# Expert weights in place early and new orders for every engine in a two-stage attention and mixture-of-experts kernel

**Profile.** One profiled execution on the slowest core, in us unless ns is written; L12 is line 12 of the kernel. 1 busy time (PEld: TensorE's weight loads), 2 busy tenths in 40 slices (PEclk: granted clock), 3 DMA queues, 4 the chain that ended last, 5 costly groups with the idle time before them and its releaser, 6 DMA issues.

```text
span 205.0 us, 3664 instructions
## 1 busy us (share of the span) xinstructions
PE 176.5 (86%) x1252; PEld 126.9 (62%) x1252; DVE 116.9 (57%) x292; ACT 114.5 (56%) x230; POOL 74.6 (36%) x123
## 2 busy tenths in 40 slices
PE   6648986599989897966858999999999999999994
PEld 5325964456535463433324566553699999899993
DVE  2488597388844999938637879871022345222122
ACT  4951344178678433743326857798666529574630
POOL 2334608067988887954309412421000010000000
PEclk9999999799999999995799999999999999999999
DMA  5931123422990023336150000000000000100000
GB/s 166 293 119 49 28 90 116 129 91 63 367 333 8 0 83 96 118 95 250 43 156 24 0 5 0 0 3 0 3 0 0 3 0 2 30 0 3 0 0 26
DMA packets 9874, 14.30 MB, mean 70 GB/s; under 512 B 1232, under 2 KB 5976, under 8 KB 9592
## 3 DMA queue, kind: packets, MB, share of 16 engines
q1 hardware_dynamic: 9152, 13.71, 20.3%
q10 hardware_dynamic: 704, 0.36, 0.8%
HBM read 10.66 MB, written 3.67 MB: 70 GB/s over the span
## 4 chain that ended last, share of the span: by engine, by line
PE 52%; DVE 16%; DMA 13%; ACT 7%; issue 5%; POOL 3%; SPq 1%; ACTq 1%; DVEq 0%; POOLq 0%
PE s L784 31%; PE avp L784 13%; DVE negmax L598 6%; PE misc L784 5%; DMA q_place_cc<-low 4%; DMA k_rows<-low 3%; DVE q_op L656 3%; DMA k_rows_self<-low 3%; DVE own_part L639 2%; DMA k_self<-k_rows_self 2%; DMA w_sb<-w_dram 2%; ACT probs L508 2%; ACT q_op L490 2%; DVE low L618 1%; PE misc L831 1%
## 5 line engine op out<-in xcount | busy, mean ns | idle before, releaser
L598 DVE TENSOR_REDUCE negmax<-s 128x1 f32<-128x512 f32 (+1 forms) x96 | 61.1, 684 | 18.7 <-PE s L784 18.6
L498 ACT ACTIVATE probs<-s 128x512 f32<-128x512 f32 x96 | 53.5, 594 | 30.9 <-PE s L784 30.0
L386 POOL TENSOR_SCALAR q_op<-negmaxT,col 8x256 fp32r<-8x256 f32 x64 | 30.1, 481 | 28.6 <-ACT negmaxT L486 28.6
L784 PE MATMUL s<-k_cross,q_op 128*128 128x512 f32 x64 | 26.9, 458 | 8.3 <-DVE negmax L598 4.3
L508 ACT ACTIVATE probs<-s,col 128x256 f32<-128x256 f32 x64 | 24.8, 484 | 13.5 <-PE s L784 10.9
L784 PE MATMUL s<-q_op,k_cross 128*128 128x512 f32 x64 | 27.0, 453 | 1.9 <-POOL q_op L386 1.4
L784 PEld LDWEIGHTS s<-k_cross,q_op 128*128 128x128 f32 x64 | 12.2, 197 | 16.8 <-issue 10.6
L343 POOL TENSOR_TENSOR rstd<-veps,mhalf 128x2 f32<-128x2 f32 (+1 forms) x8 | 6.3, 791 | 37.2 <-DVE veps L577 37.0
L784 PE MATMUL s<-k_self,q_op 128*128 128x256 f32 x64 | 14.9, 345 | 5.7 <-issue 3.9
L784 PEld LDWEIGHTS s<-q_op,k_cross 128*128 128x128 f32 x64 | 11.8, 194 | 11.7 <-ACT probs L498 6.0
L784 PE MATMUL s<-wT_hi,w_hi 128*128 128x256 f32 x64 | 18.9, 295 | 0.0
(11 more groups left out here) (102 smaller groups left out, 254.6 us busy)
## 6 DMA issues: line engine op xcount, KB each, us to landing
w_sb<-w_dram SPq DMA_DIRECT2D x16, 256.0 KB, 6.1
k_cross<-k_rows SPq DMA_DIRECT2D x2, 1024.0 KB, 5.8
k_rows<-part SPq DMA_DIRECT2D x4, 256.0 KB
pw<-proj_dram SPq DMA_DIRECT2D x3, 256.0 KB, 5.6
c_sb<-ctx_in_dram SPq DMA_DIRECT2D x2, 256.0 KB, 7.5
k_self<-k_rows_self SPq DMA_DIRECT2D x1, 512.0 KB, 3.3
k_rows<-low SPq DMA_DIRECT2D x2, 256.0 KB
q_op<-q_rows SPq DMA_DIRECT2D x8, 48.0 KB
```

Source lines behind the costliest of these rows:

```text
L386: nc.gpsimd.tensor_scalar(q_op[0:MAX_ROWS, b, groups[gi], j, :], negmaxT[:, u % 2, L * gi:L * (gi + 1)].bitcast(F32), col[0:MAX_ROWS, MAX_ ...
L498: nc.scalar.activation(probs[:, n % NP_TILES, :], s2[:, n % S2_BANKS, :], ACT.Exp, scale=SCALE).then_inc(probs_ready, 1)
L598: nc.vector.tensor_reduce(dst, scores, AXX, ALU.max, negate=True).then_inc(s1_read, 1)
L784: return nc.tensor.matmul(dst, lhsT, rhs, start=start, stop=stop)
```

**Timings so far.**

- median of 3 runs: 208.04 us (207.4 to 208.13)
- the profiled execution: 206.79 us, its span 205.0 us
- PE busy: 176.5 us (86%)
- DVE, ACT, POOL busy: 116.9, 114.5, 74.6 us
- mean granted TensorE clock: 0.975

**Reference program.**

```python
q = _ln(latents, sa_ln_g, sa_ln_b)
x = latents + _mha(q, q, sa_in_w, sa_in_b, sa_out_w, sa_out_b)
qc = _ln(x, ca_q_ln_g, ca_q_ln_b)
kv = _ln(tokens, ca_kv_ln_g, ca_kv_ln_b)
x = x + _mha(qc, kv, ca_in_w, ca_in_b, ca_out_w, ca_out_b)
# _fuse_moe
h = _ln(x, ln_g, ln_b)
logits = h @ rw.T + rb
vals, idx = jax.lax.top_k(logits, K)
gates = jax.nn.softmax(vals, axis=-1)
h1 = jax.nn.gelu(jnp.einsum('nd,efd->enf', hf, fc1_w) + fc1_b[:, None, :], approximate=False)
eo = jnp.einsum('enf,edf->end', h1, fc2_w) + fc2_b[:, None, :]
gathered = eo[idx_f, jnp.arange(N)[:, None], :]
mixed = (gathered * gates_f[..., None]).sum(axis=1).reshape(x.shape)
return x + mixed
```

**Modification.** All arithmetic and all tile shapes stay. SyncE now issues all of `load_w2` and the first two `load_w1` straight behind the input loads (they stood behind the store and spread of "kc" 0), the stores of "kc" 1 follow those of "kc" 0, and "cc" 1 is the last item it stores. The remaining `load_w1` stand between the stores and spreads of "sc" and "kc", with `cut_w1` moved forward on GpSimd. The order of splits becomes "sq" 0, "sk" 0, "sc" 1, "kc" 0, "kc" 1, "cq" 0, "cc" 1. The statistics of the second context move from unit 2 to the start of the kernel, and its normalization, transposes and projections (`cT`, `kc`, `cv` 1) into units 0 and 1. The calls on TensorE, ScalarE, VectorE and GpSimd are put in a new order throughout. Shown below: the bank order, SyncE, and the parts of GpSimd, VectorE and TensorE around the start and around unit 7; ScalarE's list follows them and is left out.

```diff
-BANKS = """xT.0 sq.0.0 sq.0.1 xT.1 sk.0.0 sc.1 sk.0.1 vs.0 vs.1 cT.0 cv.0 kc.0 m.0 m.1 m.2 oT.0.0.0 oT.0.0.1 m.3 aT.0.0
-op.0.0 yT.0 cq.0.0 cq.0.1 cT.1 oT.0.1.0 cv.1 oT.0.1.1 kc.1 aT.0.1 op.0.1 m.4 yT.1 cc.1 m.5 m.6 m.7 m.8 m.9
-oT.1.0.0 oT.1.0.1 aT.1.0 op.1.0 m.10 wT.0 m.11 rt.0 gT.0 bb.0 oT.1.1.0 oT.1.1.1 aT.1.1 op.1.1 wT.1 rt.1 gT.1
-bb.1"""
-SPLITS = """sq.0.1 sc.1 sk.0.1 kc.0 cq.0.1 kc.1 cc.1"""
+BANKS = """xT.0 sq.0.0 sq.0.1 sk.0.0 sk.0.1 xT.1 vs.0 sc.1 cT.0 vs.1 cv.0 kc.0 m.0 cT.1 kc.1 cv.1 m.1 m.2 oT.0.0.0 oT.0.0.1
+aT.0.0 op.0.0 m.3 yT.0 cq.0.0 cq.0.1 m.4 oT.0.1.0 oT.0.1.1 aT.0.1 op.0.1 m.5 yT.1 cc.1 m.6 m.7 m.8 m.9 oT.1.0.0
+oT.1.0.1 aT.1.0 m.10 op.1.0 wT.0 m.11 rt.0 gT.0 bb.0 oT.1.1.0 oT.1.1.1 aT.1.1 op.1.1 wT.1 rt.1 gT.1 bb.1"""
+SPLITS = """sq.0.1 sk.0.1 sc.1 kc.0 kc.1 cq.0.1 cc.1"""
 NORMS = """x.0 x.1 c.0 c.1 y.0 y.1 w.0 w.1"""
...
-SPREAD = (("cc", 1), ("kc", 0), ("kc", 1), ("sc", 1))
+SPREAD = (("kc", 0), ("kc", 1), ("sc", 1), ("cc", 1))
...
-            set_q(0, 0, 1, 0); set_q(0, 0, 1, 1); set_q(0, 0, 1, 2); set_q(0, 0, 1, 3); store("sc", 1, 0); store("sc", 1, 1)
-            store("sc", 1, 2); store("sc", 1, 3); store("sc", 1, 4); store("sc", 1, 5); spread("sc", 1, 0)
-            spread("sc", 1, 1); spread("sc", 1, 2); spread("sc", 1, 3); spread("sc", 1, 4); store("kc", 0, 0)
-            store("kc", 0, 1); store("kc", 0, 2); spread("kc", 0, 0); load_w2(0); load_w1(0); load_w1(1); load_w2(1)
-            load_w2(2); load_w2(3); load_w2(4); load_w2(5); load_w2(6); load_w2(7); set_q(1, 0, 1, 0); load_w1(2)
-            set_q(1, 0, 1, 1); set_q(1, 0, 1, 2); load_w1(3); set_q(1, 0, 1, 3); store("kc", 1, 0); store("kc", 1, 1)
-            load_w1(4); store("kc", 1, 2); load_w1(5); store("cc", 1, 0); store("cc", 1, 1); spread("kc", 1, 0)
-            store("cc", 1, 2); spread("cc", 1, 0); spread("cc", 1, 1); spread("cc", 1, 2); load_w1(6); spread("cc", 1, 3)
-            load_w1(7)
+            load_w2(0); load_w2(1); load_w2(2); load_w2(3); load_w2(4); load_w2(5); load_w2(6); load_w2(7); load_w1(0)
+            load_w1(1); set_q(0, 0, 1, 0); set_q(0, 0, 1, 1); set_q(0, 0, 1, 2); set_q(0, 0, 1, 3); store("sc", 1, 0)
+            store("sc", 1, 1); store("sc", 1, 2); load_w1(2); store("sc", 1, 3); store("sc", 1, 4); store("sc", 1, 5)
+            load_w1(3); spread("sc", 1, 0); spread("sc", 1, 1); spread("sc", 1, 2); spread("sc", 1, 3); spread("sc", 1, 4)
+            store("kc", 0, 0); store("kc", 0, 1); store("kc", 1, 0); store("kc", 1, 1); store("kc", 0, 2)
+            spread("kc", 0, 0); load_w1(4); load_w1(5); store("kc", 1, 2); spread("kc", 1, 0); load_w1(6); load_w1(7)
...
-            add_self_bias(); first_parts("sq", 0, 1); power("c", 0); norm_context(0, 0); norm_context(0, 1)
-            first_parts("sc", 1); first_parts("sk", 0, 1); first_parts("kc", 0); set_max_rows(0, 0); set_max_rows(0, 1)
-            set_max_rows(0, 2); set_max_rows(0, 3); set_max_rows(1, 0); set_max_rows(1, 1); set_max_rows(1, 2)
-            set_max_rows(1, 3); power("c", 1); set_max_rows(2, 0); set_max_rows(2, 1); zero_max_rows(0, 0)
-            norm_context(1, 0); set_max_rows(2, 2); set_max_rows(2, 3); set_max_rows(3, 0); zero_max_rows(0, 1)
-            power("y", 0); set_max_rows(3, 1); set_max_rows(3, 2); set_max_rows(3, 3); add_cross_bias(0); norm_context(1, 1)
...
+            add_self_bias(); first_parts("sq", 0, 1); power("c", 0); norm_context(0, 0); norm_context(0, 1); power("c", 1)
+            norm_context(1, 1); first_parts("sk", 0, 1); norm_context(1, 0); first_parts("sc", 1); cut_w1(0); cut_w1(1)
+            set_max_rows(0, 0); set_max_rows(0, 1); set_max_rows(0, 2); set_max_rows(0, 3); first_parts("kc", 0)
+            first_parts("kc", 1); set_max_rows(1, 0); set_max_rows(1, 1); set_max_rows(1, 2); set_max_rows(1, 3); cut_w1(2)
+            cut_w1(3); zero_max_rows(0, 0); zero_max_rows(0, 1); set_max_rows(2, 0); set_max_rows(2, 1); set_max_rows(2, 2)
+            cut_w1(4); power("y", 0); add_cross_bias(0); set_max_rows(2, 3); set_max_rows(3, 0); set_max_rows(3, 1)
...
-            norm_latents(0); norm_latents(1); split_direct("sq", 0, 0, 0); split_direct("sq", 0, 0, 1); split("sq", 0, 1)
-            context_stats(0); split_direct("sk", 0, 0, 0); split_direct("sk", 0, 0, 1); maxima(0); maxima(1); maxima(2)
-            maxima(3); maxima(4); maxima(5); split("sc", 1); split("sk", 0, 1); maxima(6); maxima(7); negmax_split(0)
-            maxima(8); maxima(9); maxima(10); maxima(11); maxima(12); maxima(13); maxima(14); maxima(15); maxima(16)
-            negmax_split(1); maxima(17); maxima(18); maxima(19); maxima(20); split("kc", 0); maxima(21); maxima(22)
-            maxima(23); negmax_split(2); context_stats(1); maxima(24); maxima(25); maxima(26); maxima(27); maxima(28)
...
+            norm_latents(0); norm_latents(1); split_direct("sq", 0, 0, 0); context_stats(0); split_direct("sq", 0, 0, 1)
+            context_stats(1); split("sq", 0, 1); split_direct("sk", 0, 0, 0); split_direct("sk", 0, 0, 1); maxima(0)
+            maxima(1); maxima(2); split("sk", 0, 1); maxima(3); maxima(4); maxima(5); maxima(6); maxima(7); negmax_split(0)
+            split("sc", 1); maxima(8); maxima(9); maxima(10); maxima(11); maxima(12); maxima(13); maxima(14); maxima(15)
+            negmax_split(1); split("kc", 0); maxima(16); maxima(17); maxima(18); maxima(19); maxima(20); maxima(21)
+            maxima(22); maxima(23); maxima(24); maxima(25); negmax_split(2); maxima(26); split("kc", 1); maxima(27)
...
-            fill("xT", 0); fill("sq", 0, 0); fill("sq", 0, 1); fill("xT", 1); fill("sk", 0, 0); fill("sc", 1); pass1(0)
-            pass1(1); pass1(2); fill("sk", 0, 1); pass1(3); fill("vs", 0); pass1(4); pass1(5); fill("vs", 1); fill("cT", 0)
-            pass1(6); pass1(7); pass1(8); fill("cv", 0); fill("kc", 0); pass1(9); pass1(10); fill("m", 0); pass1(11)
-            pass1(12); pass1(13); pass1(14); pass2(0); pass1(15); pass2(1); pass2(2); pass1(16); pass1(17); pass2(3)
-            pass1(18); pass2(4); pass1(19); fill("m", 1); pass2(5); pass1(20); pass2(6); pass1(21); times_v(0); times_v(1)
-            pass2(7); pass1(22); pass1(23); pass2(8); pass2(9); times_v(2); times_v(3); pass2(10); pass2(11); pass1(24)
...
-            pass1(44); pass2(32); pass1(45); pass1(46); pass2(33); pass2(34); pass1(47); pass1(48); pass2(35); fill("yT", 1)
-            pass2(36); pass1(49); pass2(37); pass1(50); fill("cc", 1); pass1(51); pass2(38); fill("m", 5); pass2(39)
-            times_v(16); times_v(17); pass1(52); pass1(53); times_v(18); times_v(19); pass2(40); pass1(54); pass1(55)
-            pass2(41); pass1(56); pass2(42); pass1(57); pass2(43); pass1(58); pass2(44); fill("m", 6); pass2(45); pass1(59)
...
+            fill("xT", 0); fill("sq", 0, 0); fill("sq", 0, 1); fill("sk", 0, 0); fill("sk", 0, 1); pass1(0); pass1(1)
+            fill("xT", 1); pass1(2); fill("vs", 0); pass1(3); fill("sc", 1); pass1(4); pass1(5); fill("cT", 0); pass1(6)
+            fill("vs", 1); pass1(7); fill("cv", 0); pass1(8); fill("kc", 0); fill("m", 0); pass1(9); pass1(10)
+            fill("cT", 1); pass1(11); pass1(12); pass1(13); pass2(0); pass1(14); fill("kc", 1); pass1(15); pass2(1)
+            pass2(2); fill("cv", 1); pass2(3); fill("m", 1); pass2(4); pass2(5); times_v(0); times_v(1); pass2(6); pass1(16)
+            pass2(7); pass1(17); pass1(18); pass2(8); pass1(19); pass2(9); times_v(2); times_v(3); pass2(10); pass2(11)
+            pass1(20); pass1(21); pass1(22); pass2(12); pass1(23); pass2(13); pass1(24); pass2(14); pass1(25); pass2(15)
...
+            fill("yT", 0); pass2(21); fill("cq", 0, 0); pass2(22); pass2(23); fill("cq", 0, 1); pass2(24); times_v(10)
+            times_v(11); pass1(32); pass1(33); pass2(25); pass2(26); pass1(34); pass2(27); pass2(28); pass1(35); times_v(12)
+            times_v(13); pass2(29); pass2(30); pass1(36); pass1(37); pass2(31); pass1(38); pass1(39); pass1(40); times_v(14)
+            times_v(15); pass1(41); pass1(42); fill("m", 4); fill("oT", 0, 1, 0); pass1(43); pass1(44); fill("oT", 0, 1, 1)
...
```

More of the change, by code:

```diff
@@ L320, in load_w2 @@
                 sp.dma_start(w2_sb[:, e], w2[:, e]).then_inc(ld_w2, 16)
-            set_q(0, 0, 1, 0); set_q(0, 0, 1, 1); set_q(0, 0, 1, 2); set_q(0, 0, 1, 3); store("sc", 1, 0); store("sc", 1, 1)
-            store("sc", 1, 2); store("sc", 1, 3); store("sc", 1, 4); store("sc", 1, 5); spread("sc", 1, 0)
-            spread("sc", 1, 1); spread("sc", 1, 2); spread("sc", 1, 3); spread("sc", 1, 4); store("kc", 0, 0)
-            store("kc", 0, 1); store("kc", 0, 2); spread("kc", 0, 0); load_w2(0); load_w1(0); load_w1(1); load_w2(1)
-            load_w2(2); load_w2(3); load_w2(4); load_w2(5); load_w2(6); load_w2(7); set_q(1, 0, 1, 0); load_w1(2)
-            set_q(1, 0, 1, 1); set_q(1, 0, 1, 2); load_w1(3); set_q(1, 0, 1, 3); store("kc", 1, 0); store("kc", 1, 1)
-            load_w1(4); store("kc", 1, 2); load_w1(5); store("cc", 1, 0); store("cc", 1, 1); spread("kc", 1, 0)
```

(143 more changed lines are left out.)

7 lines of the change are left out of this document (removed).

**Forecast.** TensorE was taken to bound the kernel, 176.5 of 205.0 us busy, so only its gaps and clock could gain. 14.7 - 7.4 = 7.3 us won, from 208.0 to 200.7 us, between 195 and 207.

**Outcome.** The edit cost 1.9% of the run time.

The changed kernel takes 211.56 us (median of 4 runs, 210.78 to 212.37) against 207.72 us of the kernel before beside it: a ratio of 1.0187, 95% interval 1.0137 to 1.0237. The change is 1.9% slower. The profiled execution took 210.78 us, its span 209.0 us, 4.0 us more than before.

The account below looks back on a forecast made before the run.

Parts of the forecast that it names:

- 14.7 us to be won: TensorE's gaps at two places, outside start and end, plus the lower clock after each: together some 14.7 us winnable.
- 7.4 us given back: Costs of the change: statistics at the start 1.4 us, "sc" wait 2, "cc" wait 2.5, one more clock drop 1.5.
- takes "kc" 1 and nearly all expert weights out of the way of "cc": Before unit 8: batch 1's queries no longer sit behind the "kc" 1 stores, its 1 MB read and three expert loads.
- The sentence on the other side: Strongest contrary case: late "sc" and "cc" leave 3.9 and 6 us gaps, slow clock behind, start delayed: 209 us; slower 0.15.
- The gaps of TensorE: Outside start and end, TensorE's gaps stand in two places, at 34 us and around "cc", both hanging on operands through DRAM.
- the 3.3 us that the prediction gave the queries: Second gap place: after 3.8 us under VectorE's name, TensorE waits 3.3 us for the queries "cc" of batch 1.
- The wait for "sc": Before unit 2: "sc" is split some 2 to 3 us later; of its 10.6 us path a 2 us wait remains.
- The wait for "cc": Before tile 64: "cc" is projected after tile 56 instead of 50, leaving a wait of 2.5 us.
- The statistics at the start: Before the first scores: second-context statistics, 0.87 us, and two operations behind them, about 0.55 us, cost 1.4 us.
- stays as it was: Expert stage: predicted unchanged, with no term in the sum.
- the 3.7 us that the prediction read from the clock: After the two gaps the granted clock is 0.88 over 14 us and 0.83 over 12, about 1.7 and 2.0 us lost.
- the second gap of the kernel before: Around "cc" of batch 1: 3.8 us under VectorE's name, then 3.3 for queries; clock 0.83 over 12 us behind.

**Why the prediction was wrong.**

The forecast was 200.7 us, by a sum of 14.7 us to be won less 7.4 us given back. The change measured 211.56 us against 207.72. In what follows "sc" are the self-attention operands of batch 1, "kc" the keys of cross-attention and "cc" its queries for batch 1, all sent through DRAM; a number behind a name is the batch.

**The main cause.** The changed kernel is slower because two transfers were put on the path of engines that work through one list in order, in the middle of self-attention: a store and a load. The remainder of the cross-attention keys of batch 0 was issued behind 1 MB of parts and took 13.4 us to land. VectorE stood 4.5 us for the one buffer it frees, with the row maxima of unit 3 behind it, and TensorE 4.1 us for these. The loads of experts 4 and 5 were issued behind that landing, and GpSimd stood 6.6 us at the cut of expert 4, with the norm of batch 0 behind it. The two delays ran side by side: the statistics that VectorE makes for this norm came at 66.30 to 67.06 us, the end of the cut at 67.04, so that taking one away leaves the other. With the remainder stored ahead of the second batch's parts alone, the ratio to the kernel before fell from 1.0187 to 1.0082; with the norm also ahead of the cut it fell to 0.9768 (0.9693 to 0.9843). These two moves, with every other part of the change in place, turn 1.9% slower into 2.3% faster. A smaller share is the new order of the expert stage, below.

**The step that failed.** The prediction counted as won that the change takes "kc" 1 and nearly all expert weights out of the way of "cc", and listed what is given back: the start, "sc", "cc" and the clock. It followed the transfers only to the place they left. They were moved to the middle of self-attention, ahead of a remainder that VectorE waits for and of a cut that GpSimd waits for, and no term of the sum stood for that: the cost was put at nothing without a reason. In its place the runs showed a new wait of 4.1 us in unit 3 with the held-up norm behind it; undoing both moved the ratio by 0.042. The two lists showed it beforehand: two of the three stores of "kc" 1 ahead of the last store of "kc" 0 (not all behind, as the description of the change has it), and `cut_w1(4)` ahead of `power("y", 0)`. The sentence on the other side, 209 us by late "sc" and "cc", missed it as well.

**What was right, and what stays open.** The gaps of TensorE do hang on operands sent through DRAM, and the new orders do win once the two moves are made: 204.28 us beside 208.91 of the kernel before. But they do not win where the prediction said. With the two moves TensorE still stands 4.7 us for "sc" and 4.7 us for "cc", 9.4 us in all against 3.9, 3.8 and 2.7, or 10.4 us, in the kernel before (the 3.3 us that the prediction gave the queries are three waits, the longest 2.7). Its last wait is this one:

```profile
104.38 0.47 PE L784 MATMUL s<-k_cross,q_op 128*128 128x512 f32 x1 [2.71 <-DMA q_op<-q_place_cc]
```

With the two moves the same tile, the first of unit 8, starts at 102.77 us, 1.6 us sooner, and the first expert product at 142.84 instead of 146.42. Which part of the new orders brings this was not tested.

**Terms that were mis-sized.** The wait for "sc" was put at 2 us and was 5.1: its last store took 8.3 us where 5.9 were read from before, and taking the two expert loads out of its chain brought that to 7.1 (the wait was then 3.7 us, but TensorE came to it late, and the tile behind it started no sooner). The wait for "cc" was put at 2.5 us and was 4.7. The statistics at the start were put at 1.4 us, and the first scores came 1.1 us later. Neither "sc", "cc" nor the start decided the outcome: all three waits are about as long in the run that is 2.3% faster.

**The expert stage "stays as it was": no.** From its first product to the last output it took 57.4 us instead of 56.4. The new order lets TensorE wait 1.47 us for the gelus of one expert, against 0.36 before:

```profile
181.28 2.05 PE L782 MATMUL avp<-w_sb,probs 128*128 128x128 f32 x16 [1.47 <-ACT probs L506]
```

With the old orders of this stage the changed kernel took 209.56 us, 1.0062 of the kernel before. Its trace is 1.1 us shorter there; the ratio fell by more, 1.25%, and the rest of that is not explained.

**The clock was over-sized.** Read from the mean clock, 0.68, 0.68 and 0.67 over 9, 9 and 7 us, the three stretches lose 9 x 0.32 + 9 x 0.32 + 7 x 0.33 = 8.1 us. With matmuls that nothing reads put into the gaps the time fell by only 0.9%, about 1.8 us; they held the mean clock at 0.992 in three of ten executions, and these took 209.28 to 210.17 us. So the 3.7 us that the prediction read from the clock in the same way, as winnable in the kernel before, were probably worth less too; there it was not tested. As a length they were counted short: behind the second gap of the kernel before the mean clock was still 0.91 from 97 to 112 us, beyond the stretch that the prediction read.

**The named part.** The second expert weights loaded early, alone in the kernel before, gave a ratio of 1.0017 (0.9977 to 1.0057). That fits that nothing had waited for them where they stood.

**What to carry to other kernels.**

When a new order takes transfers out of one gap, find where they now stand in the issue list, and which engine's list has a wait for whatever is behind them: in a kernel of hand-written lists like this one, a load or a store that lands late holds up every later call in the list that waits for it, also calls that need no transfer. A gap that is closed can reappear at the next engine that stands on the same transfers, so judge a repair by the time of the next milestone (here the first tile of unit 8, reckoned from the first of unit 2: 2.2 us sooner after the first move, 6.2 after both), not by the wait that went. Two engines can be held up side by side; then the second delay shows only when the first is gone. Put work that TensorE will need soon ahead of cuts and copies that wait for a load.
